# Seven product sums re-paired over the PSUM banks, so that each bank is signalled and drained alone, with seven VectorE operations in place of six

## The edit

The seven products are summed in another order, so that other pairs share a bank. Before, bank 0 held products 5,3 and 0,4, bank 1 held 1,5 and 4,2, and the third drain operation read one sum out of each of the two. Now bank 0 holds 1,5 and 0,4, bank 1 holds 4,2 and 5,3, and no operation reads two banks. Bank 0 is drained by three operations (one of 512 columns and two of 256), bank 1 by one of 512, bank 2 by two of 512, bank 3 by one of 512. TensorE signals each of banks 0, 1 and 2 when its last sum is complete (before: banks 0 and 1 together, then 2), and waits before each of the four banks (before: at banks 0, 2 and 3).

```diff
-ND = 6
+ND = 7
@@ drain
-                dve.wait_ge(macc_done, 2 * h + 1)
-                dve.scalar_tensor_tensor(o[:, 2:4], m[:, 0:2], c2, o[:, 2:4], ALU.mult, ALU.add).then_inc(drained, 1)
-                dve.scalar_tensor_tensor(o[:, 0:2], m[:, 2:4], c2, o[:, 0:2], ALU.mult, ALU.add).then_inc(drained, 1)
-                dve.wait_ge(drained, ND * h + 2)
-                dve.scalar_tensor_tensor(o[:, 1:3], m[:, 1:3], c2, o[:, 1:3], ALU.mult, ALU.add).then_inc(drained, 1)
-                dve.wait_ge(macc_done, 2 * h + 2)
+                dve.wait_ge(macc_done, 3 * h + 1)
+                dve.scalar_tensor_tensor(o[:, 0:4:3], m[:, 0:2], c2, o[:, 0:4:3], ALU.mult, ALU.add).then_inc(drained, 1)
+                dve.scalar_tensor_tensor(o[:, 2], m[:, 0], c2, o[:, 2], ALU.mult, ALU.add).then_inc(drained, 1)
+                dve.scalar_tensor_tensor(o[:, 1], m[:, 1], c2, o[:, 1], ALU.mult, ALU.add).then_inc(drained, 1)
+                dve.wait_ge(macc_done, 3 * h + 2)
+                dve.wait_ge(drained, ND * h + 3)
+                dve.scalar_tensor_tensor(o[:, 1:3], m[:, 2:4], c2, o[:, 1:3], ALU.mult, ALU.add).then_inc(drained, 1)
+                dve.wait_ge(macc_done, 3 * h + 3)
                 dve.scalar_tensor_tensor(o[:, 0:4:3], m[:, 4:6], c2, o[:, 0:4:3], ALU.mult, ALU.add).then_inc(drained, 1)
-                dve.wait_ge(drained, ND * h + 3)
+                dve.wait_ge(drained, ND * h + 4)
                 dve.scalar_tensor_tensor(o[:, 1:3], m[:, 4:6], minus_c2, o[:, 1:3], ALU.mult, ALU.add).then_inc(drained, 1)
                 dve.wait_ge(ffn2_done, NK * (h + 1))
-                dve.wait_ge(drained, ND * h + 5)
+                dve.wait_ge(drained, ND * h + 6)
                 dve.scalar_tensor_tensor(o[:, 1:3], macc[:, 6 * HD:7 * HD].unsqueeze(1).broadcast_to([P, 2, HD]), c2,
                                          o[:, 1:3], ALU.mult, ALU.add).then_inc(drained, 1)
@@ tensor
-            PRODUCTS = ((5, 3), (0, 4), (1, 5), (4, 2), (2, 0), (3, 1), (6, 6))
+            PRODUCTS = ((1, 5), (0, 4), (4, 2), (5, 3), (2, 0), (3, 1), (6, 6))
@@ ffn2
-                    if pair == 0 and h > 0 and i in (0, 4, 6):
-                        te.wait_ge(drained, ND * (h - 1) + {0: 3, 4: 5, 6: 6}[i])
+                    if pair == 0 and h > 0 and i % 2 == 0:
+                        te.wait_ge(drained, ND * (h - 1) + (3, 4, 6, 7)[i // 2])
@@
-                    if pair == NK - 1 and i in (3, 5):
+                    if pair == NK - 1 and i in (1, 3, 5):
                         mm.then_inc(macc_done, 1)
```

## The computation

```python
o1 = _ln(x + attn_out, g1, be1)
ffn = jax.nn.relu(o1 @ W1.T + b1) @ W2.T + b2      # 512 -> 2048 -> 512
return _ln(o1 + ffn, g2, be2)
```

## The kernel as it stood

| | |
|---|---|
| time, median of 3 runs | 1430.68 us (1430.46 to 1431.2) |
| profiled execution | 1430.76 us, span 1428.9 us |
| TensorE matmul busy | 1361.9 us, 95% of the span |
| VectorE busy | 1164.0 us, 81% |
| ScalarE busy | 656.4 us, 46% |
| granted TensorE clock, mean | 0.985 of full |
| chain that ended last | TensorE 81%, VectorE 12% |
| `ffn1` matmuls (L1049) | x6120, 273 ns each |
| `ffn2` matmuls (L1068, L1069, L1070) | x5376, 274 ns each |
| drain operations (L715 to L725) | x32 each, 742 to 751 ns |
| start of the first drain | 124.8 us |
| start of the last drain | 1416.4 us; L715 had waited 1.7 us there for TensorE |

### Profiler output for the unedited kernel

The page is one execution under the profiler, slowest core; times in us unless marked ns, Lnnn a source line. Parts: engine busy times, 40 slices in busy tenths (PEclk is TensorE's granted clock), DMA queues, the critical chain, the costliest instruction groups (busy, mean ns, idle before and its releaser), DMA issues.

```text
span 1428.9 us, 32379 instructions
## 1 busy us (share of the span) xinstructions
PE 1361.9 (95%) x13415; PEld 1198.2 (84%) x13415; DVE 1164.0 (81%) x2415; ACT 656.4 (46%) x1058; POOL 85.1 (6%) x122
## 2 busy tenths in 40 slices
PE   6759899999999999999999999999999999999996
PEld 5648788888888888888888888888888888888885
DVE  6799778798887879888787988878798887878765
ACT  6565354443544445344544534454453445434332
POOL 0450000000000000000000000000000000000000
PEclk9879999999999999999999999999999999999998
DMA  9202223040222304132230302213031220301100
GB/s 352 84 1 57 36 52 71 2 92 31 63 60 50 74 2 86 37 63 60 49 75 1 90 33 63 61 48 74 2 87 37 63 60 16 75 2 20 41 31 30
DMA packets 134562, 79.69 MB, mean 56 GB/s; under 512 B 122384, under 2 KB 124176, under 8 KB 130448
## 3 DMA queue, kind: packets, MB, share of 16 engines
q1 hardware_dynamic: 133984, 77.35, 21.5%
q10 hardware_dynamic: 432, 0.27, 0.1%
HBM read 30.42 MB, written 16.78 MB: 33 GB/s over the span
## 4 chain that ended last, share of the span: by engine, by line
PE 81%; DVE 12%; issue 2%; DMA 2%; SPq 1%; ACT 1%; POOL 1%; DVEq 0%; POOLq 0%; ACTq 0%
PE hps L1049 39%; PE macc L1068 13%; PE macc L1070 12%; PE macc L1069 12%; DVE hlo L693 3%; DVE o1b L718 2%; DVE o1b L716 1%; DVE o1b L715 1%; DVE hf L684 1%; DMA gzb<-in_w2T 1%; PE aux L1015 1%; PE aux L1005 1%; PE aux L967 1%; PE aux L987 1%; DVE hf L685 1%
## 5 line engine op out<-in xcount | busy, mean ns | idle before, releaser
L1049 PE MATMUL hps<-oT,w1hi 128*128 128x256 f16 x4080 | 684.7, 273 | 12.2 <-DVE w1lo L771 8.8
L1049 PE MATMUL hps<-oT,w1lo 128*128 128x256 f16 x2040 | 557.4, 273 | 0.0
L1068 PE MATMUL macc<-w,hhi 128*128 128x256 f16 x1792 | 490.9, 274 | 21.8 <-DVE o1b L718 12.4
L1069 PE MATMUL macc<-w,hhi 128*128 128x256 f16 x1792 | 490.7, 274 | 0.0
L1070 PE MATMUL macc<-w,hlo 128*128 128x256 f16 x1792 | 490.7, 274 | 0.0
L1049 PEld LDWEIGHTS hps<-oT,w1hi 128*128 128x128 f16 x4080 | 399.9, 98 | 60.0 <-issue 9.3
L417 ACT ACTIVATE hhi<-hf 128x896 f16<-128x896 f32 x256 | 242.7, 948 | 345.0 <-PE macc L1070 257.0
L406 ACT ACTIVATE hf<-hps,b1S,cc 128x256 f32<-128x256 f32 x256 | 144.2, 563 | 372.8 <-PE hps L1049 371.3
L683 DVE TENSOR_TENSOR hf<-hf 128x256 f32<-128x256 f32 x256 | 108.3, 423 | 219.4 <-ACT hf L408 219.2
L693 DVE TENSOR_TENSOR hlo<-hf,hhi 128x896 f16<-128x896 f32 x256 | 279.2, 1091 | 0.0
L1068 PEld LDWEIGHTS macc<-w,hhi 128*128 128x128 f16 x1792 | 175.7, 98 | 62.3 <-issue 30.7
(11 more groups left out here) (184 smaller groups left out, 985.4 us busy)
## 6 DMA issues: line engine op xcount, KB each, us to landing
xb<-in_x SPq DMA_DIRECT2D x16, 1024.0 KB, 5.1
out_y<-o1b SPq DMA_DIRECT2D x15, 1024.0 KB, 3.9
w<-in_w1T SPq DMA_DIRECT2D x4, 1024.0 KB, 14.1
o1b<-in_w2T SPq DMA_DIRECT2D x2, 1024.0 KB, 16.1
peb<-in_pe_parts SPq DMA_DIRECT2D x48, 32.0 KB, 4.6
w1lo<-in_wqT SPq DMA_DIRECT2D x1, 1024.0 KB, 8.4
w1lo<-in_wfc SPq DMA_DIRECT2D x1, 1024.0 KB, 10.6
oT<-in_w2T SPq DMA_DIRECT2D x1, 1024.0 KB, 14.4
```

The source lines that it names most:

```text
L1049: mm = te.matmul(hidden_[:, q], w[:, c, cols_], oT[:, slot, o, 2 * half_:2 * half_ + 2, c], start=(k == 0), stop=(k == 3 * NC - 1))
L1068: te.matmul(out_, hhi[:, s, a], w2[:, pair, 0, m], start=(pair == 0 and i % 2 == 0), stop=False)
L1069: te.matmul(out_, hhi[:, s, a], w2[:, pair, 1, m], start=False, stop=False)
```

## On the chip

The kernel needs nearly the same time, 0.4% more.

| | before | after |
|---|---|---|
| median | 1430.68 us (5 runs, 1430.46 to 1433.06) | 1437.08 us (5 runs, 1435.09 to 1438.26) |
| profiled execution | 1430.76 us, span 1428.9 us | 1435.09 us, span 1433.3 us |
| mean granted clock | 0.985 | 0.985 |

The ratio is 1.004 with a 95% interval of [1.0026, 1.0053]: the changed kernel is slower by 0.3 to 0.5%, beyond the scatter.

The account below looks back on a forecast made before the run. TensorE was taken to bound the kernel, idling at drains; each drain ending about 0.18 us later gave +5.6 us over 31 drains, the last drain ending some 0.5 us sooner: +5.1 us, 1435.8 us, range 1431.0 to 1438.5.

Parts of the forecast that it names:

- The stall at bank 0 goes: At bank 0, the third drain operation ends 1.54 us after the drain's start, not 2.18, removing TensorE's 0.4 us stall.
- It comes back before banks 2 and 3, and 0.18 us more: TensorE idles away the saved 0.4 us before banks 2 and 3, plus 0.18 us, as the last drain operation decides.
- The two terms of the drain's growth: In VectorE's drain: 0.13 us for two 256-column operations replacing one of 512, up to 0.08 for the fourth operation's second semaphore.
- The second wait of the fourth operation: In VectorE's drain, the fourth operation waits for a second semaphore besides its predecessor, adding up to 0.08 us.
- The sum: Over 31 drains +5.6 us, the last drain ending some 0.5 us sooner: +5.1 us in all, 1435.8 us.
- The last drain, for which VectorE waits: The last drain starts six matmuls (0.65 us) sooner and ends some 0.5 us sooner.
- The strongest way to the other side: At bank 0, 0.40 us really gained in each half, with room for a later bank 3: 1418 us; faster by over 0.2%: 0.07.

## Review

### Why the prediction was right

The cause of the loss is the length of the row of drain operations on VectorE. It grew from 4.36 to 4.55 us, and TensorE, which bounds the kernel, may not write the last bank of `macc` before the row's last operation is done. The change made the release of the first bank 0.66 us earlier and that of the last one 0.19 us later, and 0.19 us is what each drain lost: the 29 periods between the second and the 31st drain took 1214.34 us for 1208.95.

- **The stall at bank 0 goes.** Predicted, and so it is: TensorE's matmuls pass from `ffn1` to bank 0 at their usual 0.11 us, where 0.55 us were lost before. The prediction took the idle time for the loss, 0.40 us at bank 0 and 0.24 at bank 3; the matmuls' starts give 0.55 and 0.12. Its sum goes by the end of the drain and does not use them, but its price for the opposite outcome does.
- **It comes back before banks 2 and 3, and 0.18 us more.** This is what happened, and the step that decided: 0.65 us are lost before bank 2 and 0.19 before bank 3, 0.84 in all for 0.67. The matmul into the last bank starts 0.06 us after the last drain operation in both kernels.
- **The two terms of the drain's growth.** Two operations of 256 columns were put at 0.80 us where one of 512 takes 0.66, called 0.13 more though it is 0.14. The trace has 0.39 us each, so 0.12 to 0.13 us more. With only one operation of the old drain split in two, the drain grew by 0.13 us and the kernel from 1431.8 to 1435.8 us. The Trainium skill, page "Perfetto Trace Analysis", section "Optimizing Scalar/DVE Operations", names a fixed overhead of about 125 ns for each VectorE operation on PSUM; the trace agrees (twice 0.39 less 0.66 is 0.12 us). The second wait of the fourth operation, in front of its wait for its predecessor, was put at up to 0.08 us; with that wait moved to the drain's start the drain took 4.49 us for 4.55, so it is 0.07. The forecast of 0.18 us in all thus has room for only some 0.05 us of it, without a reason given, and is a little short there. The Trainium skill, page "Perfetto Trace Analysis", section "Identifying Dependency Chains", says that for an instruction with waits on several engines extra instructions may be put in front of it; that this is the form of these 0.07 us fits the run but is not shown by it.
- **The sum.** Predicted 0.18 us a drain (4.54 us long), measured 0.19 (4.55). The last drain, for which VectorE waits, was expected to start 0.65 us sooner, as bank 0's signal comes six matmuls earlier. It started 35.16 us after the one before it, for 35.62; with the 0.19 us lost on the way that is 0.65. From the start of the first drain to the end of the last the profiled executions took 1295.91 and 1301.18 us, 5.3 us more where 5.1 were predicted. The medians differ by 6.4 us. That leaves 1.1 us which no drain holds. Runs of one kernel differ by more than that: the kernel before took 1427.8 to 1435.3 us in 25 runs on one chip, the shortest at a mean granted clock of 0.986 and the longest at 0.979, and the first drain began anywhere from 123.9 to 127.6 us in the profiles. The cause of the 1.1 us stays open. The 0.18 us a drain was no luck, but that the forecast total of 1435.8 us came as near as 1.3 us to the median of 1437.08 partly was.
- **The strongest way to the other side, 1418 us, in which the 0.4 us of idle time at bank 0 is really gained.** It did not happen, and the runs show what it would take. With one 0.65 us operation left out of the drain, the old order went from 1431.7 only to 1428.0 us, as it still stood at bank 0; the new order went to 1416.0 us. The earlier bank 0 is worth 12 us there, 9.35 of them in the 29 periods, and nothing in the full row, where the last operation binds.
- **What else could have been the cause.** The old kernel with the change's signals and bank waits, but its own six operations, took 1432.9 beside 1431.7 us, a ratio of 1.0007 [0.9996, 1.0019]. The changed kernel with nothing but its operations at bank 0 put in another order, so that the fourth operation of the drain no longer waits for the one just ahead of it, took 1429.5 beside 1431.7 us with a drain of 4.36 us, and that has the new pairing, all signals and all seven operations. So neither the pairing nor the signals nor the count of operations costs time but through the drain's length.

### What to carry to other kernels

Where a consumer frees several buffers one after another and the producer fills them all, the producer's loss is set by the worst of (time that a buffer comes free, less time that it would be reached); an earlier first buffer gains only what the last one allows. So sum the consumer's whole row of operations before splitting one of them to free a buffer early. Here a split cost 0.13 us, an operation's wait for its predecessor 0.11 us (it started 0.77 us after the predecessor's start, without the wait 0.66), and a second wait in front of that one 0.07 us more. If the split is wanted, order the row so that an operation does not need the one just ahead of it: doing that for the fourth operation alone gave back the whole loss.

One such place is left in both kernels. The drain's last operation waits for its predecessor behind a second wait and starts 0.84 to 0.85 us after the predecessor's start, where 0.66 is usual. With TensorE bound by the drain's end, as in the changed kernel, up to 0.19 us a drain or some 6 us in all could be had there; this is an estimate from these starts, and no run tried it.

### What the runs showed of the hardware

A wait that was long satisfied is not always free. Ahead of a VectorE operation that must also wait for its predecessor, such a wait added 0.07 us (idle of 3.3 against 1.1 us over 32 drains). Elsewhere it added nothing: with one more wait ahead of the drain's first operation the 29 periods took 1208.85 us for 1208.95, and where the short operations came first, the fourth operation stood behind two waits, both satisfied by then, and still started 0.66 us after the third. Reading two PSUM banks in one operation cost nothing of note: 751 ns for the old operation that read both, 750 ns for a new one that reads a single bank and likewise waits for its predecessor.
